# A two-layer sign convolution on eight cores: second-layer bits in three parts, first-layer sums by halves, an earlier matmul for the means, and matmuls of zeros in TensorE's gaps

## What was changed

The bits of a pair's second layer are made in parts of 2, 2 and 4 channels, six instructions in place of four, and conv1 waits for each part by itself, the first half of conv1 thus for the first and then the second part. conv0 signals each half; ScalarE sums it by halves of four channels, four instructions of 112x448 a pair in place of two of 112x896, and GpSimd adds them up in two steps. The means of pair p + 1 are brought ahead of all of conv0 of pair p + 2, not after its first two channels. The matmuls of zeros before the first conv0 have 512 columns in place of 128, with counts of 34, 9 and 5, and there are new ones: 5 between the first two conv0, 7 after the second (these accumulate zeros onto the slot), and 4 ahead of the last pair's conv1. For the last two pairs VectorE makes the last pair's bits before the second add of the pair before it, and the last two pairs, not one, are stored by halves.

```diff
 MEANS0_AT = MEAN1_AT + PAIR
 HALVES = 2
 HALF = GROUP // HALVES
+BIT_PARTS = (range(0, 2), range(2, 4), range(4, 8))
 BANK_CHANNELS = 512 // SLOT_PITCH
 LEAD = 4
 PLACE_PAIR, STORE_ROWS_PAIR, LOAD_BANDS_PAIR = 0, 1, 3
-WARM_UP = (56, 10, 4)
+WARM_UP = (34, 9, 5, 5, 7)
+LAST_WARM_UP = 4
+WARM_W = 512
 RING = 2
 SUMS = 8
-HALVED = 1
+HALVED = 2
 CONSTANTS = 10
 FIRST_FILLS = 4
 AVERAGERS = 2
...
         pairs = sb("pairs", [H, BUFFERS, GROUP, PAIR, W], F32)
         bands = sb("bands", [H + 1, BAND_RING, REGION], FP8)
         signs = [sb(f"signs{layer}", [H + 1, RING, GROUP, PAIR, W + 2], BF16) for layer in range(LAYERS)]
-        unread = [sb(f"unread{layer}", [H, RING, GROUP, W], BF16) for layer in range(LAYERS)]
+        unread = sb("unread", [H, RING, GROUP, W], BF16)
+        unread_halves = sb("unread_halves", [H, RING, HALF, W], BF16)
         pair_sums = sb("pair_sums", [H, SUMS, 2 * PAIR], F32)
         means = sb("means", [H, SLOTS, 2 * PAIR], F32)
-        conv_sums = sb("conv_sums", [H, SUMS, PAIR], F32)
+        conv_sums = sb("conv_sums", [H, SUMS, HALVES, PAIR], F32)
         compared = sb("compared", [H, GROUP, W], BF16)
         steep = sb("steep", [H, GROUP, W], BF16)
         averager = sb("averager", [H, H], F32)
         minus_averager = sb("minus_averager", [H, H], F32)
-        idle = sb("idle", [H, M], BF16)
+        idle = sb("idle", [H, WARM_W], BF16)
         probe = sb("probe", [H, 1], BF16)
         row_taps = sb("row_taps", [COPIES, GROUPS, GROUP, LAYERS, TAPS, TAPS], F32)
         rows = sb("rows", [COPIES, ROW_W], FP8)
...
                                         0.0, -1.0, ALU.min, ALU.max).then_inc(sign0_ready, 1)
 
             def total(p):
-                pool.wait_ge(conv_sum_ready, PAIR * (p + 1))
+                pool.wait_ge(conv_sum_ready, PAIR * (HALVES * p + 1))
                 if p >= SUMS:
 
                     pool.wait_ge(means_ready, p - SUMS + 1)
-                nc.gpsimd.tensor_tensor(pair_sums[:, p % SUMS, 0:PAIR], image_sums(p), conv_sums[:, p % SUMS, :],
-                                        ALU.add).then_inc(totals_ready, 1)
+                where = pair_sums[:, p % SUMS, 0:PAIR]
+                nc.gpsimd.tensor_tensor(where, image_sums(p), conv_sums[:, p % SUMS, 0, :], ALU.add
+                                        ).then_inc(half_totals_ready, 1)
+                pool.wait_ge(half_totals_ready, p + 1)
+                pool.wait_ge(conv_sum_ready, PAIR * HALVES * (p + 1))
+                nc.gpsimd.tensor_tensor(where, where, conv_sums[:, p % SUMS, 1, :], ALU.add).then_inc(totals_ready, 1)
 
             total(0)
             for p in range(PAIRS - 1):
...
                         pool.wait_ge(sign0_ready, PAIR * p)
                     nc.gpsimd.tensor_scalar(steep[:, :, :], item(even), minus_mean0(even), STEEP,
                                             ALU.add, ALU.mult).then_inc(steep_ready, 1)
-                    pool.wait_ge(conv0_ready, p + 1)
+                    pool.wait_ge(conv0_ready, HALVES * (p + 1))
                     pool.wait_ge(steep_ready, p + 1)
                     clip0(even)
                     pool.wait_ge(compared_ready, p + 1)
...
                 if i >= RING:
 
                     act.wait_ge(image_sum_ready, i - RING + 1)
-                nc.scalar.activation(unread[0][:, i % RING, :, :], item(i), ACT.Copy, scale=-1.0,
+                nc.scalar.activation(unread[:, i % RING, :, :], item(i), ACT.Copy, scale=-1.0,
                                      accum_out=image_sum(i)).then_inc(image_sum_ready, 1)
 
-            def sum_conv(i):
-                p = i // PAIR
-                act.wait_ge(conv0_ready, p + 1)
+            def sum_conv(i, half):
+                p, count = i // PAIR, (i // PAIR * HALVES + half) * PAIR + i % PAIR
+                act.wait_ge(conv0_ready, HALVES * p + half + 1)
                 if p >= SUMS:
 
                     act.wait_ge(totals_ready, p - SUMS + 1)
-                if i >= RING:
-
-                    act.wait_ge(conv_sum_ready, i - RING + 1)
-                nc.scalar.activation(unread[1][:, i % RING, :, :], slot_of(i), ACT.Copy,
-                                     accum_out=conv_sums[:, p % SUMS, i % PAIR:i % PAIR + 1]).then_inc(conv_sum_ready, 1)
+                if count >= RING:
+
+                    act.wait_ge(conv_sum_ready, count - RING + 1)
+                nc.scalar.activation(unread_halves[:, count % RING, :, :], slot_of(i)[:, channels_of(half), :], ACT.Copy,
+                                     accum_out=conv_sums[:, p % SUMS, half, i % PAIR:i % PAIR + 1]
+                                     ).then_inc(conv_sum_ready, 1)
 
             def compare(i):
                 p = i // PAIR - SLOTS
...
                 sum_image(i)
 
             for p in range(PAIRS):
-                for j in range(PAIR):
-                    sum_conv(p * PAIR + j)
+                for half in range(HALVES):
+                    for j in range(PAIR):
+                        sum_conv(p * PAIR + j, half)
 
                 end = min(summed + 2 * PAIR, (p + 1 + LEAD) * PAIR, ITEMS)
                 for i in range(summed, end):
...
                 else:
                     nc.vector.tensor_copy(means[:, p % SLOTS, 0:PAIR], means1(p)).then_inc(means_taken, 1)
 
-            def bit1(p, half):
+            def bit1(p, part):
                 if p >= RING:
 
                     dve.wait_ge(conv1_ready, HALVES * (p - RING + 1))
-                channels = channels_of(half)
+                channels = slice(part.start, part.stop)
                 for i in range(p * PAIR, (p + 1) * PAIR):
                     nc.vector.scalar_tensor_tensor(sign_of(1, i, channels), slot_of(i)[:, channels, :], minus_mean1(i),
                                                    item(i)[:, channels, :], ALU.subtract, ALU.is_le).then_inc(sign1_ready, 1)
...
             for p in range(PAIRS):
                 take_means(p)
                 dve.wait_ge(means_taken, p + 1)
-                for half in range(HALVES):
-                    bit1(p, half)
-                for half in range(HALVES):
+                for part in BIT_PARTS:
+                    bit1(p, part)
+                if p == PAIRS - 1:
+                    add(p - 1, HALVES - 1)
+                for half in range(HALVES - 1 if p == PAIRS - 2 else HALVES):
                     add(p, half)
                 g = p // GROUP_PAIRS + 1
                 if g < GROUPS and p % GROUP_PAIRS == PLACE_PAIR:
...
 
 
                 for _ in range(count):
-                    nc.tensor.matmul(slots[:, SLOTS - 1, GROUP - 1, 0:M], idle[:, :], idle[:, :], start=True, stop=True,
-                                     skip_group_check=True)
+                    nc.tensor.matmul(slots[:, SLOTS - 1, GROUP - BANK_CHANNELS:GROUP, :].rearrange("m c w -> m (c w)"),
+                                     idle[:, 0:M], idle[:, :], start=True, stop=True, skip_group_check=True)
+
+            def keep_warm(slot, count):
+
+                for _ in range(count):
+                    nc.tensor.matmul(slots[:, slot, 0:BANK_CHANNELS, 0:PAIR * W], idle[:, 0:M],
+                                     idle[:, 0:BANK_CHANNELS * PAIR * W].rearrange("h (c w) -> h c w", c=BANK_CHANNELS),
+                                     start=False, stop=True, skip_group_check=True)
 
             def bring_own_mean0(i):
                 pe.wait_ge(image_sum_ready, i + 1)
...
                 g = p // GROUP_PAIRS
                 channels = channels or range(half * HALF, (half + 1) * HALF)
                 if layer == 1:
-                    pe.wait_ge(sign1_ready, (HALVES * p + half + 1) * PAIR)
+                    parts = [count for count, part in enumerate(BIT_PARTS) if part.start in channels]
+                    pe.wait_ge(sign1_ready, (len(BIT_PARTS) * p + parts[0] + 1) * PAIR)
                 elif p < SLOTS:
                     pe.wait_ge(first_sign0_ready, (p + 1) * PAIR)
                 else:
...
                 if layer == 0 and p % GROUP_PAIRS == 0 and half == 0:
                     pe.wait_ge(bands_loaded[g], (H // COPIES + LAYERS) * DMA)
                 for c in channels:
+                    if layer == 1 and c > channels.start and c in [part.start for part in BIT_PARTS]:
+                        pe.wait_ge(sign1_ready, (len(BIT_PARTS) * p + parts[1] + 1) * PAIR)
                     for dx in range(TAPS):
                         at = ((layer * GROUP + c) * TAPS + dx) * PITCH
                         last = nc.tensor.matmul(
...
                             stop=(layer == 1 and dx == TAPS - 1), skip_group_check=True)
                 if layer == 1:
                     last.then_inc(conv1_ready, 1)
-                elif channels.stop == GROUP:
+                else:
                     last.then_inc(conv0_ready, 1)
 
             pe.wait_ge(idle_set, 1)
...
             conv(0, 0, 1)
             bring_own_mean0(2)
             bring_own_mean0(3)
+            warm_up(WARM_UP[3])
```

(10 more changed lines are left out.)

## The computation

```python
def _conv_ref(x, kernel):            # depthwise, 3 x 3, values of both +1 or -1
    xq, kq = ste_sign(x), ste_sign(kernel)
    kh, kw, C, mult = kernel.shape
    return jax.lax.conv_general_dilated(xq, kq.reshape(kh, kw, 1, C * mult), window_strides=(1, 1),
               padding='SAME', feature_group_count=C, dimension_numbers=('NHWC', 'HWIO', 'NHWC'))

def _gn(v, G=32, eps=1e-5):          # 32 groups of 8 channels
    B_, H_, W_, C_ = v.shape
    g = v.reshape(B_, H_, W_, G, C_ // G)
    m = jnp.mean(g, axis=(1, 2, 4), keepdims=True)
    s = jnp.var(g, axis=(1, 2, 4), keepdims=True)
    return ((g - m) / jnp.sqrt(s + eps)).reshape(v.shape)

def reference(x, L0_conv_kernel, L1_conv_kernel):     # x: (16, 112, 112, 256) float32
    x = x + _conv_ref(_gn(x), L0_conv_kernel)
    x = x + _conv_ref(_gn(x), L1_conv_kernel)
    return x
```

## The kernel as it stood

| | |
|---|---|
| time, median of 3 runs | 209.95 us |
| time of the profiled execution | 209.43 us |
| span of its slowest core | 207.9 us |
| busy, share of the span: PE / PEld / DVE / ACT / POOL | 87% / 77% / 77% / 74% / 46% |
| busy from 40 to 160 us, by engine: PE / DVE / ACT / POOL | 112.93 / 105.0 / 105.77 / 67.68 us of 120 |
| granted TensorE clock: 0 to 8, 8 to 16, 16 to 24, 24 to 32 us | 1.00, 0.58, 0.50, 0.50 |
| granted TensorE clock: 40 to 195 us, 195 to 208 us | 1.00, 0.58 |
| one bit1 instruction, 112x448 (DVE L424) | 679 ns mean, x128 |
| one add, 112x896 (DVE L433) | 1087 ns mean, x64 |
| one sum of conv0, 112x896 (ACT L336) | 913 ns mean, x64 |
| chain that ended last, share of the span | PE 64%, DVE 20%, issue 8%, DMA 5% |

### Its profile

The page is one execution under the profiler, slowest core; times in us unless marked ns, Lnnn a source line. Parts: engine busy times, 40 slices in busy tenths (PEclk is TensorE's granted clock), DMA queues, the critical chain, the costliest instruction groups (busy, mean ns, idle before and its releaser), DMA issues.

```text
span 207.9 us, 5383 instructions; the slowest of 8 cores (203.2 to 207.9 us)
## 1 busy us (share of the span) xinstructions
PE 181.4 (87%) x1678; PEld 159.9 (77%) x1678; DVE 159.3 (77%) x252; ACT 153.6 (74%) x288; POOL 96.6 (46%) x136
## 2 busy tenths in 40 slices
PE   7567879999999998999999999999999999999580
PEld 7446668888888888788888888888888888888460
DVE  5412157998888888889888888888889888888842
ACT  2254796988888998889888888888888888553300
POOL 2500054555555555455555555555555555553000
PEclk9855558999999999999999999999999999999955
DMA  4859999999999999999999999999999954444344
GB/s 97 257 136 280 252 261 244 282 309 323 270 263 356 357 328 312 287 343 268 234 346 371 351 326 280 312 317 253 342 356 342 330 179 148 145 146 147 127 142 138
DMA packets 9621, 54.87 MB, mean 264 GB/s; under 512 B 1614, under 2 KB 1614, under 8 KB 9594
## 3 DMA queue, kind: packets, MB, share of 16 engines
q1 hardware_dynamic: 9330, 54.23, 84.4%
q10 hardware_dynamic: 264, 0.31, 0.6%
HBM read 28.19 MB, written 26.31 MB: 262 GB/s over the span
## 4 chain that ended last, share of the span: by engine, by line
PE 64%; DVE 20%; issue 8%; DMA 5%; ACTq 1%; DVEq 0%; ACT 0%; SPq 0%
PE slots L496 62%; DVE pairs L433 16%; DVE signs L424 2%; DMA band_rows<-rows 2%; PE slots L473 2%; DMA bands<-band_rows 2%; DMA row_taps<-k 1%; ACTq L201 1%; DVE rows L192 1%; DVE signs L408 0%; DVEq L429 0%; DVE means L414 0%; DVE means L416 0%; DVE row_taps L376 0%; PE slots L461 0%
## 5 line engine op out<-in xcount | busy, mean ns | idle before, releaser
L496 PE MATMUL slots<-signs,bands 113*128 113x224 bf16 x1536 | 172.5, 267 | 15.9 <-DVE signs L424 6.4
L496 PEld LDWEIGHTS slots<-signs,bands 113*128 113x128 fp8e4 x1536 | 147.0, 102 | 36.5 <-issue 29.9
L433 DVE TENSOR_TENSOR pairs<-pairs,slots 112x896 f32<-112x896 f32 x64 | 69.6, 1087 | 20.5 <-PE slots L496 17.7
L424 DVE SCALAR_TENSOR_TENSOR signs<-slots,means,pairs 112x448 bf16<-112x448 f32 x128 | 78.8, 679 | 5.8 <-DVE means L414 4.9
L336 ACT ACTIVATE unread<-slots 112x896 bf16<-112x896 f32 x64 | 58.1, 913 | 21.4 <-PE slots L496 21.4
L324 ACT ACTIVATE unread<-pairs 112x896 bf16<-112x896 f32 x64 | 60.1, 946 | 8.2 <-DMA pairs<-x 6.3
L303 POOL TENSOR_SCALAR steep<-pairs,means 112x896 bf16<-112x896 f32 x30 | 30.3, 1012 | 57.1 <-DVE means L414 57.1
L345 ACT ACTIVATE compared<-pairs,means 112x896 bf16<-112x896 f32 x30 | 31.3, 1042 | 8.9 <-DVE means L414 7.8
L284 POOL TENSOR_SCALAR signs<-steep 112x896 bf16<-112x896 bf16 x30 | 28.4, 948 | 4.6 <-POOL steep L303 4.6
L284 POOL TENSOR_SCALAR signs<-compared 112x896 bf16<-112x896 bf16 x30 | 28.5, 951 | 0.0
L292 POOL TENSOR_TENSOR pair_sums<-pair_sums,conv_sums 112x2 f32<-112x2 f32 x32 | 6.2, 195 | 32.0 <-ACT unread L336 32.0
(11 more groups left out here) (23 smaller groups left out, 8.9 us busy)
## 6 DMA issues: line engine op xcount, KB each, us to landing
pairs<-x SPq DMA_DIRECT2D x32, 784.0 KB, 9.4
out<-pairs SPq DMA_DIRECT2D x31, 784.0 KB, 6.4
bands<-band_rows SPq DMA_DIRECT2D x12, 148.7 KB
out<-pairs SPq DMA_DIRECT2D x2, 392.0 KB, 3.1
band_rows<-rows SPq DMA_DIRECT2D x4, 152.2 KB
bands<-band_rows ACTq DMA_DIRECT2D x4, 74.6 KB
bands<-band_rows SPq DMA_DIRECT2D x4, 74.2 KB
bands<-sum_rows SPq DMA_DIRECT2D x8, 2.6 KB
```

What stands on the lines that cost most here:

```text
L424: nc.vector.scalar_tensor_tensor(sign_of(1, i, channels), slot_of(i)[:, channels, :], minus_mean1(i), item(i)[:, channels, :], ALU.subtrac ...
L433: nc.vector.tensor_tensor(where, where, taken, ALU.subtract).then_inc(added, 1)
L496: last = nc.tensor.matmul(slots[:, p % SLOTS, c, 0:PAIR * W], bands[:, g % BAND_RING, at:at + M], signs[layer][:, p % RING, c, :, dx:dx + ...
```

## On the chip

Change in run time: +1.9%.

The changed kernel takes 213.68 us (median; 213.18 to 215.74) against 210.34 us for the kernel before in the same comparison: a ratio of 1.0188, 95% interval 1.0095 to 1.028. It is slower by about 3.3 us. Some executions of a program on all eight cores run in a slower state, in which the cores of one die show a lower clock; medians and ratios here leave such runs out (one of the experiment with the bits by halves, one of that with fewer image sums ahead). The profiled execution took 213.21 us, its slowest core 211.4 us against 207.9 us before.

The account below looks back on a forecast made before the run. The prediction took VectorE and TensorE to bound a pair together, in a loop of copy of the means, bits, conv1 and adds, about 5.4 us. Sum: 210 + 6 - 5.5 - 3 = 207.5 us, range 202.5 to 212.5.

Parts of the forecast that it names:

- longer steady loop: Steady pairs: two more bit instructions delay conv1's second half and the second add; about 0.2 us a pair, +6 us over 29.
- at the start: First two conv0 at 2.4 GHz and a faster first conv1, less what zeros, loads and ScalarE's image sums withhold: -5.5 us.
- at the end: Last conv1's weight loads faster, -2 us, and an add moved behind the last bits, about -1 us: -3 us together.
- a way to 213 us: Bit instructions dearer than estimated, clock still falling at the start, only the loop's loss left; slower by over 1%: 0.23.
- the wait ahead of the first add: Steady pair: the first add starts 0.39 us after the bits; the wait was forecast to move to the second add.
- the loop that binds: Steady stretch: copy of the means, bits, conv1, adds, next copy, on VectorE and TensorE together, about 5.4 us a pair.
- the two slow conv0: Start: the two first conv0 take 4.64 us each at 1.2 GHz, both on the chain; 2.3 us at 2.4 GHz.
- a last conv1 at full clock: End: the last conv1 takes 4.24 us of weight loads against 2.28 of the one before; claimed -2 us.
- the add moved behind the last bits: End: an add put after the last pair's bits on VectorE; claimed about -1 us more.

## Afterwards

### Why the prediction was wrong

The prediction was 207.5 us, 1.2% faster: +6 us for a longer steady loop, -5.5 us at the start and -3 us at the end, most of it from clock that TensorE had lost. Measured were 213.68 us, 1.9% slower. Of the 6.2 us between the two, about 5 lie in the start and 1 in the end. The prediction also named a way to 213 us, which is close to the measurement, but by luck: its conditions were small bit instructions dearer than estimated and a clock that falls at the start all the same, and the bits cost what was estimated, and the two conv0 ran at full clock.

**The main cause** is the bits of the second layer in parts of 2, 2 and 4 channels. With the bits in two halves again, and everything else as changed, the kernel took 207.85 us, 5.8 us less and 0.9% under the kernel before; with only the parts put into the kernel before, it took 214.17 us, 1.9% more than the kernel before. In both kernels with the parts, 27 steady pairs take 152.4 us; in both without, 146.0 and 146.5 us. Nothing else of the change moves the loop by more than 0.5 us.

**The steady loop was forecast rightly in size, and in mechanism for the changed kernel.** The forecast was: six bit instructions end at 2.71 us, the second add starts at about 4.25 us, a pair grows by 0.2 us, 29 pairs cost 6 us. Measured were 2.71 us, 4.29 us, a pair of 5.62 us where it had been 5.38, and 5.9 us over 27 pairs. The reading that gave it: the wait ahead of the first add (0.39 us) was not free time to be won. It could be filled, and was, but the second half of conv1 still needed the last bits, so the wait came back as 0.58 us ahead of the second add and the loop got longer by the two added instructions. Each of these adds 0.125 us, (2.71 - 2.46) / 2, over the same elements. The Trainium skill says in "VectorE: DVE Perf Modes", in the section on the TRN2 errata, that many small tiles each pay a fixed SBUF latency and that tiles of 512 elements or more spread it; the trace agrees in kind, with 0.125 us for each added instruction of 224 elements. The page "Vector Engine (DVE) Microarchitecture Reference" of the Trainium skill, section 5.2, gives about 75 ns for an instruction after queue overlap; here, with one source in PSUM, the measurement is higher, and it decides.

What the forecast had wrong here is the loop before the change: it took the copy of the means, bits, conv1 and adds for the loop that binds, but the chain of that kernel went over TensorE's convolutions and the first add, with the bits as 2% of it from 60 to 180 us. In the changed kernel the bits are 43%: the parts moved the limit of a pair from TensorE to VectorE's bits.

**The start was the step that failed: -5.5 us forecast, -0.4 us measured.** The forecast took the two slow conv0 (4.64 us each) as time on the critical path, from the chain of the kernel before, and gave the halved duration back as time won. The durations did halve, to 2.48 us. But the second conv0 had been slow on three of the eight cores only, the slowest one among them; on the other five it took 2.48 us before the change as well, and they made the first copy of the means at 21.6 to 23.0 us, where all cores of the changed kernel make it at 22.5 to 23.5. By the median of the cores the fourth copy came at 41.1 us before and 41.4 after: nothing was won but on the slow cores. The copy of the first means came 2.1 us earlier on the slowest core (23.2 against 25.3 us), and by the fourth copy all but 0.4 us was gone. Two things stand against the gain.

First, the zeros occupy TensorE, which works in order. The first conv0 began at 15.00 us, not 13.93. The seven zeros after the second conv0 took 1.49 us, and the matmul of the first means came behind them. With fewer zeros at the start, most cores made the first copy earlier, down to 20.2 us, but the time stayed at 213.25 us, as the lead was lost again by the fourth copy.

Second, behind the slow conv0 stood another chain of nearly the same length, and this one then set the fourth copy. It is followed back here in the changed kernel, from the copies of the means (start us, us, what; some steps left out):

```profile
12.74 10.54 DMA pairs<-x
...
24.37 1.03 ACT unread L333 x2
25.39 0.93 ACT compared L355
26.33 0.57 ACT unread_halves L345 x3
...
28.56 0.20 POOL pair_sums L302
...
29.01 0.33 PE slots L493 x2
29.34 1.24 PE slots L519 x12
...
32.14 0.93 ACT compared L355
...
35.31 0.20 POOL pair_sums L302
...
35.76 0.33 PE slots L493 x2
36.09 5.22 PE slots L519 x36
```

The fourth pair's load lands at 23.3 us, ScalarE then works through sums and compares one after the other, and TensorE waits for the totals of the second and third means. On this core it waited 1.39 and 1.60 us there, and behind the second wait the clock fell once more (the windows' granted clock stands third from the end):

```profile
32.00:36.00 4.00, 2.40 (x24) 1.99 (x22) 2.86 (x4) 4.00 (x14) 1.34 (x3) 1.00 0.98 339
36.00:40.00 4.00, 4.00 (x31) 3.48 (x31) 2.88 (x7) 3.60 (x12) 2.91 (x4) 0.69 1.03 341
```

ScalarE is busy for all 4.00 us of the first stretch in which TensorE has work for 2.40. Putting the old zeros back into the changed kernel moved the fourth copy on the slowest core by 0.2 us only and gave 214.66 us, which the measurement does not tell apart from 213.68. Taking two image sums out of ScalarE's row brought no time either (213.83 us). So what the zeros bought is 1 us by the medians of the runs, and not clear of their spread. That loads, ScalarE's row and the clock behind their waits hold the start together is what the chain and the waits show; how much each of them holds was not settled, since the fourth copy differs by 2.6 to 5.8 us between the cores of one run.

**The end was mis-sized: -3 us forecast, -2.0 us measured** on the slowest cores (-1.4 us by the medians of the eight). The forecast added 2 us for a last conv1 at full clock and 1 us for the add moved behind the last bits. The last conv1 did run at full clock, and the last add ended 2.5 us sooner after the 31st copy of the means (10.75 against 13.28 us). But the moved add is not worth an add: VectorE still does it, and it can only fill a wait that conv1 leaves. With the add back in its old order, the last add ended just 0.57 us later on the slowest core. The rest was lost in the last store, which took 4.7 us behind the last add in place of 4.1; storing the last two pairs by halves, not one, was not tested by itself. For the clock, the zeros ahead of the last conv1 and the moved add count together. In the kernel before, seven of eight cores ran the last conv1 in 4.1 to 4.6 us in place of 2.50. In the changed kernel with the old zeros two of eight cores ran its second half at half the clock (2.18 and 2.40 us in place of 1.32), with the zeros but the add in its old order again two (2.40 and 2.08 us), and with both none.

The sum of the three stretches on the slowest cores, -0.4 + 5.9 - 2.0 = +3.5 us, is the difference of the profiled spans, 207.9 and 211.4 us.

### What to carry to other kernels

When a consumer is fed in smaller parts so that it starts earlier, follow the last part and not the first: in a loop that closes over the last part, each added instruction lengthens the loop by its fixed cost (here two of 0.125 us, and a pair grew by 0.24 us), and the wait that was filled ahead of one instruction returns ahead of the next. Time that a slow stretch shows on the critical chain is an upper bound of what a faster one gives back: look for the next chain behind it (here a load and a row of sums on an engine that works in order), and count the fillers' own time on the engine that they keep busy. Read such a stretch on all cores: what the slowest core lost by its clock, the others may not have lost, and then the repair only levels the cores. An instruction that is moved into a wait is worth the wait and not its own duration.

### What the runs showed of the hardware

After TensorE had waited 1.60 us (and 1.39 us some 7 us before) for totals, the granted clock on the slowest core of the changed kernel fell to 0.69 in the mean of the next 4 us, though the engine was busy in all of them, and 48 matmuls took 6.45 us. The loss came behind the wait, while the engine was at work again. But the wait does not decide it alone: on core 6 of the same run, waits of 1.49 and 1.60 us at the same two places were followed by a clock of 1.00 and the 48 matmuls in 4.80 us:

```profile
36.29 4.80 PE L519 MATMUL slots<-signs,bands 113*128 113x224 bf16 x48
```

The end of the kernel shows the same. In the changed kernel with the old zeros, TensorE idled 1.4 us ahead of the last conv1 on all eight cores; on six the clock stayed at 1.00, on two it had fallen to half for the second half of that conv1. In the kernel before, 2.76 us of idling were followed by half clock (0.50) on the slowest core, and by 1.00 on core 3, which ran the last conv1 in 2.50 us. So one core's clock behind a gap does not tell what the other cores get behind the same gap.
